# A two-layer graph kernel: the aggregation stage unrolled, with the order of every engine and of the load queue written out

### What does this kernel compute?

```python
h = jnp.maximum(_layernorm(x, axis=-1), 0.0)          # x: 4096 x 256, adj: 4096 x 4096, all float32
deg = adj.sum(axis=1)
dis = (deg + 1e-08) ** (-0.5)
a_norm = dis[:, None] * adj * dis[None, :]
x = x + (a_norm @ h) @ W0.T + b0                      # layer 0: the aggregation
h = jnp.maximum(_layernorm(x, axis=-1), 0.0)
query, key, value = h @ Wq.T + bq, h @ Wk.T + bk, h @ Wv.T + bv
a = jnp.where(mask, query @ key.T * scale, 0.0)       # mask: same graph, from ptr
scores = (a + adj + adj) * jnp.where(mask, 1.0, -1000000.0)
x = x + (jax.nn.softmax(scores, axis=-1) * mask) @ value
```

### What was edited?

The loops over groups go. All calls of the aggregation are written one by one for each engine, and all its loads are on SyncE's queue, in one written order, in place of two queues.

- A step is now a sweep: one 128-row tile of adjT, 2048 columns, 24 matmuls. A group of four tiles keeps its eight sums in all eight PSUM banks over four sweeps, after which VectorE gathers eight banks. The first two groups have two tiles each. The first super-sweeps' gathers are copies, so that `aggT` isn't zeroed. The last four tiles keep the old order (eight tail steps of 512 columns).
- There are six `raw` buffers, four `ahi` buffers in place of two of the same size, and `alo` overwrites `raw`. High parts of odd sweeps are made by GpSimd, of even sweeps by ScalarE.
- GpSimd makes the features and the degree's power, ScalarE scales them by `dis`. Degrees are no longer needed four tiles at a time.
- Three `row` buffers in place of four. Minimum and exponential of 15 of the 16 upper tiles (over their first 2048 columns) leave the aggregation; those columns are loaded again, 1 MB a tile, during the attention of the upper tiles.
- Graph numbers are made for 2050 nodes in place of 4096, the flag is read later, and the scaling of the minimum goes from GpSimd to VectorE.

```diff
-GRP = 4
+GRP = 2
-CW = 512
+CW = 2048
+GS = (2, 2, 4, 4, 4, 4, 4, 4, 4)
+SWEEPS = 2 * TILES
+TAIL = SWEEPS - NQ
+RING_A = 4
+RING_G = 8
+RAWS = 6
+EARLY = 15
...
-        row = [sb(f"row{i}", [P, N], F32) for i in range(4)]
+        row = [sb(f"row{i}", [P, N], F32) for i in range(3)]
...
+            def load_raw(w):
+                if w >= RAWS:
+                    sp.wait_ge(sweep_done, w - RAWS + 1)
+                if w < TAIL:
+                    r, sc = SWEEP[w][0], SWEEP[w][1]
+                    block_rows = (r // 2 * CHUNKS + sc) * P
+                    sp.dma_start(raw[w % RAWS][:, :], adjT[block_rows:block_rows + P, r % 2 * CW:r % 2 * CW + CW])\
+                      .then_inc(raw_loaded[w % RAWS], 16)
+                    return
...
+            load_x(0)
+            load_raw(0); load_row(0); load_raw(1); load_row(1); load_raw(2); load_row(2); load_raw(3)
+            load_row(3); load_raw(4); load_x(1)
+            load_raw(5); load_raw(6); load_row(4); load_raw(7); load_row(5); load_raw(8); load_raw(9)
...
+            def load_off(p):
+
+                if p >= 3:
+                    sp.wait_ge(offexp_done, p - 2)
+                sp.dma_start(offr[(p - 1) % 2][:, :], adj[upper_rows(p), 0:HALF]).then_inc(off_loaded[(p - 1) % 2], 16)
...
+            def features(r):
+
+                m, b = r // XR, r % XR
+                if r >= 2:
+                    pool.wait_ge(g_lo, r - 1)
+                pool.tensor_scalar(gf[r % 2][:, :], xg[m % 2][:, b, :], hs[m % 2][:, 0, b:b + 1],
+                                   hs[m % 2][:, 1, b:b + 1], ALU.mult, ALU.add).then_inc(gf_link, 1)
+                pool.wait_ge(gf_link, r + 1)
+                pool.tensor_scalar(gf[r % 2][:, :], gf[r % 2][:, :], 0.0, None, ALU.max).then_inc(gf_done, 1)
...
+            def split(w):
+
+                pool.wait_ge(raw_loaded[w % RAWS], raw_count(w))
+                if w >= RING_A:
+                    pool.wait_ge(sweep_done, w - RING_A + 1)
+                pool.tensor_copy(ahi[w % RING_A][:, :], raw[w % RAWS][:, :]).then_inc(hi_pool, 1)
...
+            split(17); degree(9); features(10); degree(10); features(11)
+            split(19); degree(11)
+            split(21); feature_scales(3); features(12); features(13)
...
+            def scaled(r):
+
+                act.wait_ge(dis_done, r + 1)
+                act.wait_ge(gf_done, r + 1)
+                if r >= RING_G:
+                    act.wait_ge(sweep_done, LAST_USE[r - RING_G] + 1)
+                act.activation(Ghi[:, r % RING_G, :], gf[r % 2][:, :], ACT.Copy, scale=dis[:, col(tile_of(r))])\
+                   .then_inc(g_hi, 1)
...
+            split(16); scaled(8); rowsum(9); rowsum(10); scaled(9)
+            split(18); scaled(10); rowsum(11); exp_row(8); scaled(11)
+            split(20); exp_row(10)
...
+            def off_row(p):
+
+                t = HT + UPPER[p]
+                act.wait_ge(offnb_done, p)
+                part = offr[(p - 1) % 2][:, :]
+                act.activation(part, part, ACT.Exp, bias=nboff[:, col(t)], scale=-OFF, accum_out=zz[:, 1, col(t)])\
+                   .then_inc(offexp_done, 1)
...
+            def split(w, part=slice(0, CW), n=0):
+
+                if hi_on_pool(w):
+                    dve.wait_ge(hi_pool, hi_rank(w))
+                else:
+                    dve.wait_ge(hi_act, n or hi_rank(w))
+                dve.tensor_tensor(alo[w % RAWS][:, part], raw[w % RAWS][:, part],
+                                  ahi[w % RING_A][:, part].bitcast(F32), ALU.subtract).then_inc(lo_dve, 1)
...
+            def gather(v, j0, j1):
+
+                r, sc, qi, first, last = SWEEP[v]
+                for j in range(j0, j1):
+                    if j == 7:
+                        dve.wait_ge(sweep_done, v + 1)
                     else:
+                        dve.wait_ge(unit_done, unit_count(v, j))
+                    lo = CW * sc + QW * (j // 2)
+                    dst = aggT[:, j % 2, lo:lo + QW]
+                    if qi < 2:
+                        dve.tensor_copy(dst, ps[j][:, :]).then_inc(acc_done, 1)
+                    else:
+                        dve.tensor_tensor(dst, dst, ps[j][:, :], ALU.add).then_inc(acc_done, 1)
...
+            split(18); least_second(8)
+            split(19); least_first(10); moments(3); scaled(11); least_second(10)
+            split(20); gather(19, 0, 8)
+            split(21)
+            split(22)
...
                     for q in range(4):
                         if q == 3:
...
+                        if q == 0 and p + 1 < HT:
+                            off_least(p + 1)
...
+            def sweep(v):
+
+                r, sc, qi, first, last_row = SWEEP[v]
+                if sc == 0:
+                    pe.wait_ge(g_lo, r + 1)
+                for h in range(2):
+                    if v == 0:
+                        pe.wait_ge(lo_dve, h + 1)
+                    elif h == 0:
+                        wait_lo(pe, v)
+                    for cl in (2 * h, 2 * h + 1):
                         for k in range(KD):
...
+                            j = 2 * cl + k
+                            if first:
+                                bank_free(qi, j)
+                            cols = slice(QW * cl, QW * cl + QW)
+                            last = mm3(pe, ps[j][:, :], Ghi[:, r % RING_G, P * k:P * k + P],
+                                       Glo[:, r % RING_G, P * k:P * k + P], ahi[v % RING_A][:, cols],
+                                       alo[v % RAWS][:, cols], first, last_row)
+                            if last_row and j < 7:
+                                last.then_inc(unit_done, 1)
+                last.then_inc(sweep_done, 1)
```

More of the change, by code:

```diff
@@ L37, with plan_sweeps, hi_on_pool, hi_rank @@
 EPS_LN = 1e-5
+GS = (2, 2, 4, 4, 4, 4, 4, 4, 4)
+XR = 4
+XGROUPS = TILES // XR
+SWEEPS = 2 * TILES
[4 more added lines that the diff above has]
+EARLY = 15
+EXP_ORDER = (0, 2, 4, 6, 8, 10, 12, 15, 14, 16, 18, 20, 22, 24, 26, 28, 30)
+LAST_ROWS = TILES - GS[-1]
+UPPER = [EARLY // 2] + [t for t in range(HT) if t != EARLY // 2]
+def plan_sweeps():
+    sweeps, r0 = [], 0
+    for gi, n in enumerate(GS[:-1]):
+        for sc in range(2):
+            for b in range(n):
+                sweeps.append((r0 + b, sc, 2 * gi + sc, b == 0, b == n - 1))
+        r0 += n
+    return sweeps
+SWEEP = plan_sweeps()
+SUPERS = 2 * (len(GS) - 1)
+ACC_END = 8 * SUPERS + 2 * NQ
+LAST_USE = {SWEEP[v][0]: v for v in range(TAIL)}
+def hi_on_pool(w):
+    return w % 2 == 1
+def hi_rank(w):
+    return sum(hi_on_pool(i) == hi_on_pool(w) for i in range(w + 1)) + (not hi_on_pool(w))
+def raw_count(w):
+    s = w % RAWS
+    return sum(16 if i < TAIL else 32 for i in range(s, w + 1, RAWS))
+def unit_count(v, j):
+    return 7 * SWEEP[v][2] + j + 1
 def gnn_kernel(nc, x, adj, adjT, W0T, b0, ptr, Wq, bq, Wk, bk, WvT, bv, out):
@@ L105, in gnn_kernel @@
         flag = sb("flag", [1, 1], I32)
[L106 to L112, removed]
+        mhalf = sb("mhalf", [P, XR], F32)
+        epsdeg = sb("epsdeg", [P, XR], F32)
+        bnst = sb("bnst", [P, XR, 6], F32)
+        mv = sb("mv", [P, XR, 2], F32)
+        pw = sb("pw", [P, 4, XR], F32)
+        hs = [sb(f"hs{i}", [P, 2, XR], F32) for i in range(2)]
         mx4 = sb("mx4", [P, CT], F32)
@@ L288, in gnn_kernel @@
         outt_stored = [sem(f"outt_stored{i}") for i in range(2)]
+        off_loaded = [sem(f"off_loaded{i}") for i in range(2)]
+        offmn_done = sem("offmn_done")
+        offnb_done = sem("offnb_done")
+        offexp_done = sem("offexp_done")
+        g_iota = sem("g_iota")
+        g_cmp = sem("g_cmp")
+        g_gid = sem("g_gid")
+        g_gidcopied = sem("g_gidcopied")
+        g_row = [sem(f"g_row{i}") for i in range(2)]
+        g_masklink = sem("g_masklink")
+        g_mn = sem("g_mn")
+        g_nb = sem("g_nb")
+        g_nexp = sem("g_nexp")
         g_load = sem("g_load")
@@ L372, in _ @@
[L372 to L408, removed]
+                    rows = x[2 * m * P + HALF * h:2 * m * P + HALF * h + 2 * P, :]
+                    sp.dma_start(xg[m % 2][:, h::2, :], rows.rearrange("(b p) d -> p b d", p=P))\
+                      .then_inc(xg_loaded[m % 2], 16)
+            def load_row(r):
+                t = tile_of(r)
+                if r < 2:
+                    for h in range(2):
+                        sp.dma_start(row_of(r)[:, HALF * h:HALF * h + HALF], adj[rows_of(t), HALF * h:HALF * h + HALF])\
+                          .then_inc(row_half[2 * r + h], 16)
+                    return
+                if r % 2 == 0 and r >= 4:
+                    sp.wait_ge(exp_done, EXP_ORDER.index(r - 4) + 1)
+                if r % 2:
+                    sp.wait_ge(rowsum_done, r - 1)
+                    if r == 3:
+                        sp.wait_ge(rowsum_upper, 2)
+                    if r - 2 == EARLY:
+                        sp.wait_ge(exp_done, EXP_ORDER.index(EARLY) + 1)
```

(161 more changed lines are left out.)

957 lines of the change are left out of this document (472 added, 485 removed).

### What does the profiler show before the change?

How to read it: one execution, slowest core, us unless ns; L and a number is a source line. 1 busy time by engine, 2 the same in 40 slices (tenths; PEclk the granted TensorE clock), 3 DMA queues, 4 the chain that set the end, 5 groups by cost and what they waited for, 6 DMA issues and landing times.

```text
span 764.1 us, 11805 instructions
## 1 busy us (share of the span) xinstructions
PE 680.4 (89%) x3752; PEld 581.6 (76%) x3752; DVE 569.1 (74%) x973; ACT 499.9 (65%) x563; POOL 135.7 (18%) x279
## 2 busy tenths in 40 slices
PE   2058989879899798999999999999999999999997
PEld 1046868768687587777777888998799999998986
DVE  6839889879798897998989757788665555555553
ACT  3898899978899888899985326565543333333332
POOL 6120200202102002020011136644100000000000
PEclk9999999989999989999999999999999999999999
DMA  8997899978898897899957012235214242424220
GB/s 318 420 385 294 317 364 359 349 302 341 317 369 338 350 346 297 328 374 345 353 184 296 6 42 70 98 97 193 97 56 139 69 138 69 138 69 136 72 83 18
DMA packets 37504, 170.72 MB, mean 223 GB/s; under 512 B 3495, under 2 KB 23112, under 8 KB 23112
## 3 DMA queue, kind: packets, MB, share of 16 engines
q1 hardware_dynamic: 33416, 111.33, 38.4%
q0 software_dynamic: 4032, 58.72, 20.4%
HBM read 163.74 MB, written 6.29 MB: 223 GB/s over the span
## 4 chain that ended last, share of the span: by engine, by line
PE 53%; issue 20%; ACT 14%; DVE 6%; POOL 5%; DMA 1%; ACTq 1%; DVEq 1%; POOLq 0%; SPq 0%
PE ps L346 16%; PE ps L348 16%; PE ps L347 16%; ACT row L665 4%; PE ps L1464 4%; ACT ahi L674 3%; ACT row L659 3%; ACT gf L682 2%; DVE aggT L1060 1%; DVE mn L947 1%; POOL xc L612 1%; POOL pw L535 1%; ACT Ghi L685 1%; DVE cmp L898 1%; DMA xc<-in_x_dram 1%
## 5 line engine op out<-in xcount | busy, mean ns | idle before, releaser
L346 PE MATMUL ps<-ahi,Ghi 128*128 128x512 f32 x512 | 206.9, 404 | 59.8 <-DVE aggT L1060 31.8
L347 PE MATMUL ps<-alo,Ghi 128*128 128x512 f32 x512 | 204.8, 400 | 0.0
L348 PE MATMUL ps<-ahi,Glo 128*128 128x512 f32 x512 | 204.6, 400 | 0.0
L970 DVE TENSOR_TENSOR alo<-raw,ahi 128x1024 fp32r<-128x1024 f32 x128 | 153.8, 1225 | 36.4 <-ACT ahi L674 29.7
L346 PEld LDWEIGHTS ps<-ahi,Ghi 128*128 128x128 f32 x512 | 99.6, 194 | 87.3 <-issue 66.7
L674 ACT ACTIVATE ahi<-raw 128x1024 fp32r<-128x1024 f32 x128 | 130.8, 1050 | 47.1 <-PE ps L348 47.0
L659 ACT ACTIVATE row<-row 128x4096 f32<-128x4096 f32 x32 | 115.7, 3614 | 11.9 <-DMA row<-in_adj_dram 10.8
L348 PEld LDWEIGHTS ps<-ahi,Glo 128*128 128x128 f32 x512 | 99.4, 194 | 21.6
L347 PEld LDWEIGHTS ps<-alo,Ghi 128*128 128x128 f32 x512 | 99.6, 195 | 20.6
L853 ACT ACTIVATE PTh<-ps 128x512 fp32r<-128x512 f32 x64 | 38.2, 599 | 96.3 <-PE ps L1464 96.3
L665 ACT ACTIVATE row<-row,nboff 128x4096 f32<-128x4096 f32 (+1 forms) x32 | 91.3, 2854 | 13.3 <-POOL nboff L551 13.3
(11 more groups left out here) (154 smaller groups left out, 1101.1 us busy)
## 6 DMA issues: line engine op xcount, KB each, us to landing
raw<-in_adjT_dram SPq DMA_DIRECT2D x64, 1024.0 KB, 8.8
row<-in_adj_dram POOLq DMA_DIRECT2D x28, 2048.0 KB, 9.4
adjr<-in_adj_dram SPq DMA_DIRECT2D x16, 1024.0 KB, 5.2
row<-in_adj_dram SPq DMA_DIRECT2D x4, 2048.0 KB, 17.2
xg<-in_x_dram SPq DMA_DIRECT2D x16, 256.0 KB, 6.4
xc<-in_x_dram SPq DMA_DIRECT2D x8, 512.0 KB, 3.8
out_dram<-x SPq DMA_DIRECT2D x4, 512.0 KB, 2.8
x_scratch<-x SPq DMA_DIRECT2D x4, 512.0 KB, 5.0
```

Source lines behind the costliest of these rows:

```text
L346: e.matmul(o, lh, rh, start=first, stop=False)
L347: e.matmul(o, lh, rl, start=False, stop=False)
L348: return e.matmul(o, ll, rh, start=False, stop=last)
L970: dve.tensor_tensor(alo[c % 2][:, t, :], raw[c % 4][:, t, :], ahi[c % 2][:, t, :].bitcast(F32), ALU.subtract).then_inc(split_lo, 1)
```

### How fast was the old version?

| | us |
|---|---|
| median of 3 runs (765.96 to 768.44) | 766.15 |
| the profiled execution | 765.85 |
| span in its profile | 764.1 |
| TensorE (PE) busy | 680.4 (89%) |
| VectorE (DVE) busy | 569.1 (74%) |
| ScalarE (ACT) busy | 499.9 (65%) |
| GpSimd (POOL) busy | 135.7 (18%) |

### Faster or slower?

The kernel now needs 4.6% less time.

The changed kernel takes 730.81 us (median of 4 runs, 729.11 to 731.58), against 766.06 us of the kernel before in the same comparison; the ratio is 0.9539, with a 95% interval of 0.95 to 0.9578. The profiled execution took 731.58 us, its span is 729.8 us. Busy over the span: TensorE 676.3 us (93%), VectorE 594.6 (81%), ScalarE 421.0 (58%), GpSimd 293.7 (40%).

The account below looks back on a forecast made before the run. The prediction took VectorE, still nearly full, and the loads to bind the aggregation, ending near 390 in place of 423 us. With 3 us returned among the upper tiles, 766 - 33 + 3 = 736 us, 8 times in 10 between 720 and 757.

Parts of the forecast that it names:

- the earlier start: Aggregation: a first sweep needs one degree, so TensorE, doing nothing from 20 to 40 us, starts about 20 us earlier.
- The pace: Steady aggregation: TensorE, VectorE and ScalarE wait for each other in turn; less ScalarE and VectorE work was to relieve this.
- The ends of the stage: Aggregation: ends near 423 us before the change and near 390 after, 33 us off.
- the 390: Aggregation's end after the change, from loads of 360 to 387 us plus a few us of start and last blocks' work.
- the 92% of full rate: Aggregation loads: 330 to 356 us at 388 to 418 GB/s become some 360 to 387 at 92% of that.
- What then binds is VectorE and the loads: Aggregation after the change: VectorE, still nearly full, and loads of 138 MB in all, some 360 to 387 us, set its length.
- VectorE's net 20 us: Aggregation: VectorE loses 15 minima (34 us), gains 16 additions (11 us) and small work, net about 20 us.
- GpSimd has room for the copies: Aggregation: GpSimd, busy 14 of 100 us, can take about 64 of ScalarE's 128 high-part pieces at 1.05 us.
- The return among the upper tiles: Upper tiles: returned minima and exponentials fit beside TensorE but sit between PSUM reads that release it; 3 us added.
- The rival of the prediction: Single load queue limits aggregation's saving to 20 us; 15 minima cost TensorE 34 us: 780 us; slower had chance 0.13.

### Why was the prediction right, and where it was off?

The prediction was 736 us in a range of 720 to 757; the kernel took 730.8. The direction and the earlier start held. The pace came, but not by the way that was told, and several sizes were off.

**The main cause: the first sweep starts 24.6 us earlier.** The prediction said that a first sweep needs one degree in place of four, and that TensorE would start about 20 us sooner. It starts at 22.3 in place of 46.9 us. That this start is worth its length is shown, not only read: with TensorE's first sweep held back by 21.3 us in the changed kernel, and nothing else altered by hand, the kernel took 751.7 us, 20.9 more. So the earlier start accounts for most of the measured 35 us. Little of it is given back: with the late start the aggregation was only 2.9 us shorter. How much of the earlier start is the single degree, and how much the smaller graph numbers, the later flag and the order of the loads, was not tried.

**The ends of the stage were misread.** The prediction let the aggregation end near 423 before and near 390 after. It ended at 452.5 and 412.6 us: I took the end of the loads for the end of the work. Both readings erred the same way, so the difference, 33 against 39.9, was closer than either. That is luck: the 390 was worked out from the rate of the loads, which turned out not to bind. The loads themselves were sized well (360 to 387 us forecast, about 375 measured), though the 92% of full rate in that sum came from no row, and its rates were read from 20 to 60 us.

**"What then binds is VectorE and the loads": half right.** The loads don't bind. After the change they run dry at about 375 us, 38 us before the last addition, and SyncE spent 169 us of the stage holding back loads of adjT blocks until TensorE had finished a sweep. VectorE binds: with 36.2 us of its work put back (reductions that nothing waits for), the kernel took 750.2 us, 19.3 more, and the aggregation grew from 390.3 to 406.1 us, about the 405.6 that it had before the change.

**VectorE's saved work was taken for a gain by itself.** The prediction counted the departure of the upper minima, less some new additions, as VectorE's net 20 us, in whichever order it works. Neither half of that held. First, from the start of the span to the last addition VectorE's busy time fell only by 5.4 us, from 381.5 to 376.1, as its low parts and low features take longer beside GpSimd's copies. With all high parts on ScalarE in the changed kernel it is 358.0 us, 23.4 less than before the change, close to the forecast. Second, less work was worth little in the old order. In the kernel before, with the upper minima and their exponentials cut away and all else as it was, VectorE's busy time fell by 33.5 us, but the kernel's only from 765.9 to 760.3, and the aggregation got 4.0 us shorter. There the engines wait in a circle: VectorE waits for ScalarE's high parts, which wait for TensorE, which waits for VectorE, and VectorE's idle time ahead of its low parts rose from 13.9 to 31.2 us (100 to 300 us).

**What the 15.3 us of pace are.** VectorE waits less: from the first matmul to the last addition it is idle for 27.2 us where it was idle for 58.2, while its busy time there rose from 347.4 to 363.1. The new order with 36.2 us of VectorE's work put back is no shorter than the old one, though it then carries 21.5 us more of VectorE's work than the old one did (402.9 against 381.5). So the departure of the minima alone gave 4.0 us of pace, the new order with as much work put back gave none, and both together gave 15.3. How they divide among the loops, the ring and the single queue was not tried one by one. That the order leans on its ring is shown: with two high buffers in place of four the changed kernel took 838.9 us, 108.1 more, as GpSimd and ScalarE stood 228 and 182 us behind TensorE.

**"GpSimd has room for the copies" missed their cost.** It had the time, but VectorE's instructions take longer beside the copies. With all high parts on ScalarE, the changed kernel took 720.0 us, 10.8 less, with ScalarE busy about 90 of 100 us, VectorE's low parts at 2303 in place of 2456 ns and its low features at 486 in place of 707 (100 to 300 us). The prediction's step judged the helper by its own busy time and left out the engine that it disturbs.

**The return among the upper tiles: 5.4 us in place of 3.** The prediction put minima between the reads of PSUM that release TensorE. With the second pass (the loads, minima and exponentials of 15 tiles) left out, the stage went from 212.5 back to 207.0 us, the 207.1 of the kernel before. The first tile takes 2.5 us of the 5.4: there VectorE waited 2.07 us for the first load, and the next reads of PSUM stood behind the minimum, as foretold. The other 2.9 us are not taken apart, as loads, minima and exponentials were left out together. The rival of the prediction, in which the single load queue lets the aggregation save only 20 us and all 34 us of minima land on TensorE's path, didn't come: the aggregation ended 39.9 us earlier, and VectorE was busy only 68 of 100 us among the upper tiles.

### What carries over to other kernels?

Look at what the first useful matmul waits for before tuning the steady state: what stood ahead of it cost 24.6 us here, and a late start counted nearly one for one (21.3 us of delay cost 20.9). Where engines wait for each other in a circle, work taken from one of them can turn into waiting: 33.5 us less for VectorE brought 4.0 us of pace in the old order. So count an engine's idle time as well as its work, and try the order and the relief together. Before copies go to an idle GpSimd, read what they do to VectorE's durations in the same stretch.

### What did the runs show of the hardware?

GpSimd and VectorE took longer where instructions of theirs that read SBUF overlapped. VectorE in the changed kernel, timeline from 170 to 180 us and at 197 us:

```profile
170.95 3.54 DVE L1032 TENSOR_TENSOR alo<-raw,ahi 128x2048 fp32r<-128x2048 f32 x1
174.41 0.47 DVE L1038 SCALAR_TENSOR_TENSOR Glo<-gf,dis,Ghi 128x256 fp32r<-128x256 f32 x1
174.81 4.48 DVE L1032 TENSOR_TENSOR alo<-raw,ahi 128x2048 fp32r<-128x2048 f32 x2
...
196.95 6.67 DVE L1032 TENSOR_TENSOR alo<-raw,ahi 128x2048 fp32r<-128x2048 f32 x3
```

GpSimd in the same stretches:

```profile
170.44 1.90 POOL L690 CAST ahi<-raw 128x2048 fp32r<-128x2048 f32 x1 [0.81 <-PE ps L420]
175.33 1.81 POOL L681 TENSOR_TENSOR deg<-deg,epsdeg 128x1 f32<-128x1 f32 x1 [2.99 <-ACT row L808]
177.21 2.50 POOL L683 TENSOR_TENSOR dis<-deg,mhalf 128x1 f32<-128x1 f32 x1
...
197.13 6.78 POOL L653 TENSOR_SCALAR pw<-mv 128x4 f32<-128x4 f32 x1 [3.03 <-DVE mv L1051]
```

A low part that takes 2.28 us in the median took 3.54 when it began inside GpSimd's copy (170.44 to 172.34): it lost 1.26 us, about the rest of the copy (1.39). In the other direction, an addition and a power of one column took 1.81 and 2.50 us beside VectorE's two-input subtractions, and take 0.19 and 0.57 us at 207 us in the same trace. An operation of 4 columns took 6.78 us, from 197.13 to 203.91, while VectorE ran three low parts back to back from 196.95 to 203.62; another of its shape takes 0.23 us. It ended only after the last of them. The Trainium skill, "SBUF — State Buffer", section "Who interferes with whom", states that a VectorE instruction with two SBUF inputs contends with a GpSimd instruction that reads SBUF. This trace agrees, with 3.54 against 2.28 us. The 10.8 us that the kernel gained with the copies on ScalarE are in keeping with that rule, and VectorE's shorter busy time there (346.7 in place of 363.1 us) is measured; that the whole gain comes from this is argued, as no run took the copies away without running them elsewhere.
